# Cross-attention and 4-bit table-lookup layer: load sizes, the order of splits and the hand-over of decode work in the first batches

## What was changed

The first loads are 512 KB instead of 256 KB, the tables come after key piece 2, and each of the last eight pieces is loaded behind a key store. TensorE turns the identity 24 times before its first product. In batch 0 the low part of a key group is made a step later, and pieces are split one a step but for one step of two. Of tile 0's 17 decode operations, numbers 12 to 16 pass on to batch 1, and of tile 1's the last two pass on to batch 2; the turns in batches 1 and 2 come later, and the first weight staging of tile 0 has a buffer of its own. The row factor and row write before the last layer come one and two units later. (In the diff `decode(tile, op)` numbers the same 17 operations: 0 spread bits, 1 flips, then leaves and picks.)

```diff
@@ constants
-    FIRST_PIECES = (range(3, 4), range(4, 5), range(5, 7), range(7, 8), range(8, 10), range(10, 11), range(11, 13),
-                    range(13, 14))
+    WARM = 24
+    FIRST_PIECES = ((3,), (4,), (5,), (6,), (7,), (8,), (9, 10), (11,))
+    CARRY = {1: ((12, 13), (14,), (15,), (16,)), 2: ((15,), (16,))}
+    OWN = {1: {4: 0, 5: 1, 6: 2, 7: 3}, 2: {2: 0, 3: 1, 4: 2, 5: 3, 6: 4, 7: 5}}
+    LAST_OP = {0: 11, 1: 14}
+    CTX_AT = {1: (2, 4), 2: (4, 7)}
-    TURN_AT = [None, 3] + [1] * (NB - 3)
+    TURN_AT = [None, 5, 3] + [1] * (NB - 4)
+    SECOND_AT = [None, 7, 6] + [4] * (NB - 4)
@@ staging: the first weight staging of tile 0
+            if b == 0 and i == D0:
+                return x_split_all, first_stored
@@ SyncE: the loads at the start
-            first_context(0, first_ctx_in[0])
-            first_keys(0, first_wk_in)
-            first_context(1, ctx_in[0])
-            first_keys(1, a_raw_in[0])
-            first_context(2, first_ctx_in[1])
-            first_context(3, ctx_in[1])
+            load_context(0, 0)
+            load_split(0)
+            load_context(0, 1)
             for k in range(1, A_SLOTS):
                 load_split(k)
-                if k == 1:
+                if k == 2:
                     sp.dma_start(cos_t[:, :], rope_cos).then_inc(tables_in, 16)
                     sp.dma_start(sin_t[:, :], rope_sin).then_inc(tables_in, 16)
-            load_split(A_SLOTS)
-            load_split(A_SLOTS + 1)
@@ SyncE, batch: after the store of key group g
-                    if first and A_SLOTS + 2 + g < A_PIECES:
-                        load_split(A_SLOTS + 2 + g)
+                    if first:
+                        load_split(A_SLOTS + g)
...
-                        if g == 2 and b - 1 in V_ROW:
+                        if g == 3 and b - 1 in V_ROW:
                             store_row(V_ROW[b - 1], 1)
-                        if g == TURN_AT[b] + 2:
+                        if g == SECOND_AT[b]:
                             store_weights(b - 1, D1)
-                        if g in (4, 6):
+                        if b == 1 and g == 1:
+                            sp.wait_ge(dq_step, (b - 1) * DQ_STEPS + LEAF7)
+                            sp.dma_start(lut_t, lut_v[b]).then_inc(lut_in, 16)
+                        if g in CTX_AT.get(b, (5, 7)):
                             sp.wait_ge(ctx_lo, 4 * b + 4)
-                            load_context(b + 1, g // 2 - 2)
+                            load_context(b + 1, CTX_AT.get(b, (5, 7)).index(g))
@@ TensorE
             pe.wait_ge(ident_ok, 1)
+            for _ in range(WARM):
+                pe.transpose(x_ps[1][:, 0:P], ident[:, :], ident[:, :])
@@ ScalarE: the high parts at the start
-            first_context_high(0, first_ctx_in[0])
-            first_keys_high(0, first_wk_in).then_inc(first_hi, 1)
-            first_context_high(1, ctx_in[0])
-            first_keys_high(1, a_raw_in[0]).then_inc(w_hi, 1)
-            first_context_high(2, first_ctx_in[1])
-            first_context_high(3, ctx_in[1])
+            context_high(16, 0)
+            context_high(16, 1)
+            first_keys_high(0).then_inc(first_hi, 1)
+            first_keys_high(1).then_inc(w_hi, 1)
+            context_high(16, 2)
+            context_high(16, 3)
@@ ScalarE, batch 0: the last pieces
-                    piece_hi(A_PIECES - 2)
-                    piece_hi(A_PIECES - 1)
+                    for k in range(A_PIECES - 4, A_PIECES - 1):
+                        piece_hi(k)
...
                 values_high(V0)
                 if first:
+                    piece_hi(A_PIECES - 1)
@@ VectorE: the low parts at the start
             context_low(0, 0)
+            context_low(0, 1)
             first_keys_low(0, first_hi).then_inc(first_lo, 1)
-            context_low(0, 1)
             first_keys_low(1, w_hi).then_inc(w_lo, 1)
@@ VectorE, batch: the key groups
                     rope_cos(b * HKV + g, k_ps[g % 2], 1.0, g % 2, 2)
-                    if first:
-                        rope_add(b * HKV + g, g % 2)
-                        for k in FIRST_PIECES[g]:
-                            piece_lo(k)
-                        rope_low(b * HKV + g, k_stage[:, g % 2], g % 2)
-                        continue
-                    rope_sin(b * HKV + g, g % 2)
+                    if not first:
+                        rope_sin(b * HKV + g, g % 2)
                     if g:
                         rope_low(b * HKV + g - 1, k_stage[:, (g - 1) % 2], (g - 1) % 2)
                     rope_add(b * HKV + g, g % 2)
+                    if first:
+                        for k in FIRST_PIECES[g]:
+                            piece_lo(k)
+                        continue
...
+                    for op in CARRY[b][g] if g < len(CARRY.get(b, ())) else ():
+                        decode(b - 1, op)
+                    if b not in OWN:
+                        decode(b, g)
+                    elif g in OWN[b]:
+                        decode(b, OWN[b][g])
@@ VectorE, behind the key groups of batch 0
-                    piece_lo(A_PIECES - 2)
+                    for k in range(A_PIECES - 4, A_PIECES - 1):
+                        piece_lo(k)
+                    values_low(V0)
                     piece_lo(A_PIECES - 1)
-                    values_low(V0)
                     dve.wait_ge(w_lo, A_PIECES)
...
+                    decode(b, 0)
+                    decode(b, 1)
                     values_low(V1)
+                    for op in range(2, 7):
+                        decode(b, op)
                     values_low(V2)
+                    decode(b, 7)
                     context_low(4 * (b + 1), 0)
                     context_low(4 * (b + 1), 1)
+                    decode(b, 9)
                     context_low(4 * (b + 1), 2)
+                    decode(b, 10)
                     context_low(4 * (b + 1), 3)
                     values_low(V3)
+                    decode(b, 8)
+                    decode(b, 11)
+                    return
@@ VectorE, before the last layer
-                if u == NU - 6:
+                if u == NU - 5:
                     row_factor(0)
                     row_factor(1)
+                if u == NU - 4:
                     row_write(0)
```

More of the change, by code:

```diff
@@ L939, in x_high @@
                 act.wait_ge(x_stored, 2 * 16 * (2 * e + j))
+                if e == 0 and j == 0:
+                    act.wait_ge(first_stored, 16)
                 act.activation(x_split[:, HI, :], src[:, :], ACT.Copy).then_inc(x_hi, 1)
@@ L1002, in weights_high @@
                     act.wait_ge(w4_tr, tile * 2 + i - D0 + 1)
-                    if staging(tile, i)[1] is v_stored:
-                        act.wait_ge(v_stored, 16 * (tile * len(V_TURNS) + V_TURNS[i] + 1))
+                    if tile == 0 and i == D0:
+                        act.wait_ge(w_lo, A_PIECES)
+                    elif staging(tile, i)[1] is v_stored:
+                        act.wait_ge(v_stored, 16 * (v_turn(tile, i) + 1))
                     else:
@@ L1049, in batch @@
                 for g in range(HKV):
-                    if first:
-                        for k in FIRST_PIECES[g]:
[L1052 to L1056, removed]
-                        continue
-                    if g == 2 and b - 1 in V_ROW:
-                        x_high(V_ROW[b - 1], 1, x_ps[1])
+                    for k in FIRST_PIECES[g] if first else ():
+                        piece_hi(k)
                     if b in K_ROW:
@@ L1062, in batch @@
                             row_mean(K_ROW[b])
+                    if g == 3 and b - 1 in V_ROW:
+                        x_high(V_ROW[b - 1], 1, x_ps[1])
+                    if b in K_ROW:
                         if g == 3:
@@ L1070, in batch @@
                             row_norm(K_ROW[b])
-                    if not last and g == TURN_AT[b]:
+                    if not (first or last) and g == TURN_AT[b]:
                         weights_high(b - 1, D0)
-                    if not last and g == TURN_AT[b] + 2:
+                    if not (first or last) and g == SECOND_AT[b]:
                         weights_high(b - 1, D1)
@@ L1079, in batch @@
                     rope_high(b * HKV + g, k_stage[:, g % 2, HI, :], g % 2)
-                    if not last and g == TURN_AT[b] - 1:
+                    if not (first or last) and g == TURN_AT[b] - 1:
                         full_bit0()
                 if first:
-                    piece_hi(A_PIECES - 2)
-                    piece_hi(A_PIECES - 1)
+                    for k in range(A_PIECES - 4, A_PIECES - 1):
+                        piece_hi(k)
                 if last:
@@ L1389, in weights_low @@
                 staged_low(staged_count(tile, i), staging(tile, i)[0], w4_ps[i - D0])
-            def batch(b, first=False, last=False, before=None):
-                steps = Steps(dve, dq_step, b * DQ_STEPS)
-                A, B, C_, D_ = range(4)
[L1395 to L1433, removed]
```

(160 more changed lines are left out.)

55 lines of the change are left out of this document (19 added, 36 removed).

## The program it belongs to

```python
x = x + attention(layernorm(x), ctx)        # x, ctx: (8, 256, 1024) f32; 32 query heads, 8 key/value heads of 128
#   k = rope((ctx @ wk)); v = ctx @ wv; q = rope(layernorm(x) @ wq)
#   softmax(q k^T / sqrt(128) + mask) @ v, then @ wo (4096 x 1024)
h = layernorm(x)
# w[o, i] = lut4[o, idx[o, i]]: idx is built of four bit planes of qweight
y = h @ w_l.T + bias                        # the 8-bit branch is taken only for rows with a norm over 64
x = x + y
```

## Baseline

| | before |
|---|---|
| median of three runs | 2468.53 us |
| profiled execution, its own time | 2468.72 us |
| span of the profile | 2466.9 us |
| TensorE busy | 2451.5 us (99%) |
| VectorE busy | 1505.7 us (61%) |
| ScalarE busy | 1141.8 us (46%) |
| GpSimd busy | 454.9 us (18%) |
| TensorE share of the chain that ended last | 96% |

### One profiled run, no edit

One profiled execution on the slowest core, in us unless ns is written; L12 is line 12 of the kernel. 1 busy time (PEld: TensorE's weight loads), 2 busy tenths in 40 slices (PEclk: granted clock), 3 DMA queues, 4 the chain that ended last, 5 costly groups with the idle time before them and its releaser, 6 DMA issues.

```text
span 2466.9 us, 36225 instructions
## 1 busy us (share of the span) xinstructions
PE 2451.5 (99%) x13158; PEld 2118.3 (86%) x13158; DVE 1505.7 (61%) x3582; ACT 1141.8 (46%) x2499; POOL 454.9 (18%) x682
## 2 busy tenths in 40 slices
PE   8999999999999999999999999999999999999999
PEld 7998999988888888888888888888888888888887
DVE  7787777555556565565565655555565655565554
ACT  5555545454545454555554444444444444443110
POOL 1000001222222222222222222222222222222211
PEclk9999999999999999999999999999999999999999
DMA  6466568222222222222245412212121111214211
GB/s 245 160 203 198 177 218 273 80 72 87 64 86 69 78 78 77 86 69 78 69 149 189 145 60 61 73 64 67 54 73 60 61 61 61 73 56 157 91 69 52
DMA packets 178464, 255.39 MB, mean 104 GB/s; under 512 B 15600, under 2 KB 114160, under 8 KB 178288
## 3 DMA queue, kind: packets, MB, share of 16 engines
q1 hardware_dynamic: 178288, 253.08, 31.3%
HBM read 181.73 MB, written 71.30 MB: 103 GB/s over the span
## 4 chain that ended last, share of the span: by engine, by line
PE 96%; DVE 2%; ACT 1%; DMA 1%; issue 0%; POOL 0%; SPq 0%; ACTq 0%; DVEq 0%
PE bank L744 28%; PE bank L821 28%; PE bank L760 7%; PE bank L866 7%; PE bank L793 7%; PE bank L683 6%; PE bank L706 6%; PE bank L781 5%; PE bank L655 1%; PE bank L644 0%; DMA residual<-in_ctx 0%; PE bank L771 0%; PE bank L664 0%; DVE residual L1428 0%; DVE acts_split L1343 0%
## 5 line engine op out<-in xcount | busy, mean ns | idle before, releaser
L744 PE MATMUL bank<-acts_split,weights_split 128*128 128x512 f32 (+1 forms) x3360 | 769.9, 379 | 0.0
L821 PE MATMUL bank<-weights_split,small_split 128*128 128x512 f32 x3072 | 741.3, 390 | 2.3 <-DVE small_split L1652 2.2
L821 PEld LDWEIGHTS bank<-weights_split,small_split 128*128 128x128 f32 x3072 | 573.8, 188 | 121.0 <-DVE small_split L1652 2.6
L744 PEld LDWEIGHTS bank<-acts_split,weights_split 128*128 128x128 f32 x3360 | 576.8, 189 | 97.6
L1775 POOL TENSOR_SCALAR probs<-probs,row_numbers 128x256 f32<-128x256 f32 x512 | 241.3, 484 | 1331.6 <-DVE row_numbers L1642 1331.6
L1631 DVE CUSTOM_DVE_ANT_0 probs<-bank,mask_tile 128x256 f32<-128x256 f32 x512 | 197.2, 422 | 255.8 <-PE bank L760 243.3
L1148 ACT ACTIVATE probs<-probs,row_numbers 128x256 f32<-128x256 f32 x512 | 256.6, 502 | 50.6 <-DVE row_numbers L1637 46.6
L1164 ACT ACTIVATE small_split<-bank 128x512 fp32r<-128x512 f32 x127 | 75.9, 597 | 404.2 <-PE bank L793 404.2
L1768 POOL TENSOR_TENSOR rope_x<-rope_x,sin_t 128x512 f32<-128x512 f32 (+1 forms) x140 | 168.1, 1201 | 486.5 <-ACT rope_x L1131 485.8
L1603 DVE SCALAR_TENSOR_TENSOR rope_a<-bank,cos_t 128x512 f32<-128x512 f32 (+1 forms) x140 | 90.4, 646 | 272.2 <-ACT rope_x L1131 272.2
L760 PEld LDWEIGHTS bank<-small_split 128*128 128x128 f32 x1536 | 217.7, 190 | 20.5 <-issue 0.5
(11 more groups left out here) (114 smaller groups left out, 2373.9 us busy)
## 6 DMA issues: line engine op xcount, KB each, us to landing
raw<-in_L_xattn_wq SPq DMA_DIRECT2D x61, 512.0 KB, 4.4
raw<-in_L_xattn_wo SPq DMA_DIRECT2D x60, 512.0 KB, 3.5
k_scratch<-small_split SPq DMA_DIRECT2D x64, 256.0 KB, 2.3
v_scratch<-small_split SPq DMA_DIRECT2D x32, 512.0 KB, 2.9
x_scratch<-raw SPq DMA_DIRECT2D x64, 256.0 KB, 2.8
acts_split<-x_scratch SPq DMA_DIRECT2D x32, 512.0 KB, 6.3
mask_tile<-in_mask_BxSxS_ff SPq DMA_DIRECT2D x64, 256.0 KB, 3.5
small_split<-k_scratch SPq DMA_DIRECT2D x64, 256.0 KB, 2.6
```

What stands on the lines that cost most here:

```text
L744: last = pe.matmul(query_bank(j)[:, 0:wide], wq_s[:, h, c, a, :], xT[:, c, m, b * S:b * S + wide], start=c == 0 and i == 0, stop=c == C - ...
L821: last = pe.matmul(out_ps[part][:, :], o_s[:, a, u % 2 * S + t * P:u % 2 * S + (t + 1) * P], wo_s[:, h, m, n * BANK:(n + 1) * BANK], start ...
```

## Forecast, written ahead of the run

TensorE was busy 2451.5 of 2466.9 us, so only its few lost microseconds at the start, in batch 0 and near the end could be won: 2468.5 - 1.0 - 1.0 - 0.5 = 2466.0 us, range 2462.8 to 2469.0.

## On the chip

Change in run time: -0.21%.

The changed kernel takes 2463.73 us (median of 14 runs, 2461.74 to 2465.16) against 2468.44 us (14 runs, 2467.11 to 2470.27) of the kernel before on the same chips: ratio 0.9979, 95% interval 0.9971 to 0.9987, 4.7 us less. The forecast was 2466.0 us, with a range of 2462.8 to 2469.0.

The account below looks back on a forecast made before the run.

Parts of the forecast that it names:

- the first loads: Start of batch 0: 512 KB loads bring key piece 1 about 1 us earlier, second key group near 12.4; 1.0 us won.
- a smoother batch 0: Seven key groups of batch 0: 1.8 us lost to paired pieces and key parts in one step; spreading wins back 1.0 us.
- a later row factor: Before the last layer: of the 2.2 us that projections wait for VectorE, the later row factor may give 0.5.
- two terms that it put at nothing: Later last eight loads, and decode operations passed on with later turns: each expected to change nothing in the time.
- TensorE would do group 0 (the first key group) in one run: Start of batch 0: TensorE starts later, near 7.5 us, but does group 0 without a stop.
- faster products in the first group: Group 0 of batch 0: products faster than 259 ns each if the early identity turns raise TensorE's speed.
- later loads of the last eight weight pieces: Batch 0: loads come later, but piece 15 is wanted only in the third value product, some 3 us after ready.
- decode operations passed to batches 1 and 2: Batches 1 and 2: operations passed to batch 1 still end two steps ahead of their turn, also moved; nothing.
- the strongest way to a slower kernel: Start: larger loads no faster, TensorE at 8.4, group 0 products 259 ns, late decode costs a step's operation; 2471 us.

## Afterwards

### Why the prediction was right in direction and 2.3 us too careful

The forecast was 2466.0 us, as 1.0 us from the first loads, 1.0 from a smoother batch 0 and 0.5 from a later row factor. The kernel took 2463.73 us against 2468.44; between the two traces it is 4.9 us. **Main cause of what was measured:** VectorE and ScalarE work was moved out of places where TensorE waited for it. 2.2 us came between the query products and the last layer, 1.5 us between the first values of batch 1 and the queries, and only 1.2 us were left of the 3.9 us that batch 0 had won by the start of its values.

That the sum came so near is in part luck. It had 1.0 + 1.0 + 0.5 us; the same places gave 1.3 + 2.6 + 2.2, and two terms that it put at nothing were a loss of 2.8 us and a gain of 1.5.

- *Key piece 1 (the weights of the second key group) would be ready 1 us earlier with first loads of 512 KB in place of 256 KB, and the second key group start near 12.4.* Right: ScalarE rounded the piece at 9.80 in place of 11.11, and the group began at 12.17 in place of 13.43. That TensorE would do group 0 (the first key group) in one run was wrong: it stopped 0.6 and 0.8 us for the second half of the context and for piece 1, which cost nothing as piece 1 set the end. The Trainium skill says in "DMA: Bandwidth & Descriptors", Bandwidth, that larger transfers come nearer to the full rate; the trace agrees, as 2.07 MB moved in the first 9 us before, at 230 GB/s, and 2.37 MB after, at 263 GB/s; part of it may be that fewer loads had to be issued one after another.

- *The seven following key groups of batch 0 would win 1.0 us, as VectorE had two weight pieces and the low part of a key group in one step, and these were spread.* The term was mis-sized: they won 2.6 us (22.90 to 20.25). The prediction reckoned with 3.01 us a group and so saw 1.8 us to win; the groups took 2.89 (20.25 / 7). In kernels with only the pieces back in pairs, or only the high and low parts of a key group back in their own step, the stretch stayed at 20.3 us; with both it took 21.4 us. So pairs and same-step parts together cost 1.1 us, and either remedy is enough. The other 1.5 us fit TensorE's own speed in the second key group: from 13.43 to 18.16 before (4.7 us), from 12.17 to 15.40 after (3.2 us). The weight loads and products of the kernel before, from 13.5 us on, and its products from 16 us on (count: shortest/median/longest ns):

```profile
L706 PEld LDWEIGHTS bank<-small_split,weights_split x13: 286/330/333, 13.5 to 16.0; 128*128 128x128 f32 x13
L706 PE MATMUL bank<-small_split,weights_split x12: 415/415/580, 13.5 to 16.0; 128*128 128x256 f32 x12
```

```profile
L706 PE MATMUL bank<-small_split,weights_split x32: 278/283/415, 15.8 to 19.9; 128*128 128x256 f32 x32
```

The products took 415 ns until about 16.5 us and 283 ns from then on, their weight loads 330 and 192. In the changed kernel the products took 283 ns from 7.4 us on, behind the 24 turns of the identity, and in a run without the turns from 12.9 us. The granted clock of the profile reads 1.00 in all of these stretches. But near the end of a run with only the row factor and row write put back, where it reads 0.50, a weight load took 331 ns, against 188 at 1.00: by that the first stretch ran at the lower of the two levels, 1.2 and 2.4 GHz, though the profile does not show it. The Trainium skill says in "TensorE: Matmul & The Clock Gate", Part 1, that the slow level is the resting state and activity lifts it; the trace agrees, with 415 ns for the first products and 283 behind the turns. The prediction allowed for faster products in the first group and gave the second nothing. The turns alone are not what made the second group fast: without them it took 2.9 us as well, TensorE having run from 7.6 us without the stop that it had before.

- *The later loads of the last eight weight pieces would cost nothing, as the last of them, piece 15, had 3 us to spare.* This step failed. Piece 15 was rounded at 43.56 with ScalarE 2.65 us idle for it; VectorE's decode began at 45.91 (before: 44.70, though TensorE had begun the values 3.9 us later there), the next context's low parts came late, TensorE waited for them at 56.25, and 2.8 us were given back by the values of batch 1. With these loads alone put back early the kernel took 2461.07 us, 2.7 us less. The slack was counted to TensorE's use of the piece, not to VectorE's work that stands behind it in order.

- *The decode operations passed to batches 1 and 2, and the later turns, would change nothing.* The prediction passed over two lines of the same diff: the second half of a turned row and the second weight staging come a step later (in batches 3 to 5 and 3 to 6). With early loads in both kernels, putting these two back raised the time from 2461.07 to 2463.22 us: 2.15 us. Before, ScalarE waited 2 us in batch 5 for the row's store, the same tile being still in use, and TensorE stopped 0.5 us at 264.39, its weight loads 0.75:

```profile
261.38 0.60 ACT L940 ACTIVATE raw<-bank 128x512 fp32r<-128x512 f32 x1 [1.99 <-DMA x_scratch<-raw]
...
264.39 2.93 PEld L706 LDWEIGHTS bank<-small_split,weights_split 128*128 128x128 f32 x24 [0.75 <-DVE probs L1241]
```

In the changed kernel the groups of batches 3 to 6 took 1.6 us less in all, those of batch 2 0.7 us less, and from the values of batch 2 to the groups of batch 3 it took 0.7 us more. What the last two come from, and what the passed operations do by themselves, was not tried.

- *The later row factor, before the last layer, may give 0.5 us.* The mechanism was right and the size was off: 2.2 us. The single wait of 1.9 us at that place was gone, and was back with only the row factor and the row write put back (2464.95 us; a stop of 1.91 us there, and in that trace 1.6 us more behind it, with the granted clock at 0.50). Both traces with the old order have the stop, so it should have been counted whole.

What the prediction named as the strongest way to a slower kernel, TensorE starting at 8.4 us with slow products, did not come: it began at 7.39, and the products were fast.

### What to carry to other kernels

A load's slack ends at the first engine that handles it and has other work behind it in program order, not at the engine that consumes it last: ask what stands behind its split on that engine. Two remedies against the same lag need not add, so try each alone before keeping both. On a kernel whose TensorE is 99% busy, list each remaining wait with the one operation ahead of its releaser. Here the row work before the last layer, moved by one and two steps, gave 2.2 of the 4.9 us between the traces, and the batches in which a store-bound copy and a weight staging moved by one step gave 1.6. A stop of TensorE can cost more than its length: look at the granted clock behind it.

### What the runs showed of the hardware

- Products of 128x256 took 415 ns at first and 283 ns later, their weight loads 330 and 192 ns, with a granted clock of 1.00 in the profile in both; the change came at about 16.5 us in the kernel before, where TensorE had stopped between 9.4 and 10.6, and at 12.9 us without the turns, where it ran from 7.6 without a stop.
- Behind a stop of 1.91 us near the end the granted clock fell to 0.50 in one trace: weight loads took 331 ns in place of 188, products of 128x512 628 in place of 390, and 12 of them 1.6 us more. In another trace with the same stop it stayed at 1.00.
- A 512 KB load asked for at 37.44 us, with a 256 KB store just ahead and two context loads and one row load right behind it, was ready only 6.1 us later; in another trace with the same order it took 4.3 us (37.20 to 41.47). The 14 runs of the changed kernel spread over 3.4 us, six with the loads early over 0.5, but ten of another kernel with early loads over 2.0 us, so the late loads are not shown to be all of the spread.
